# Four DMAs from the sync engine in place of four VectorE copies, for each tile's own weights in the band

## The diff under test

`own_bands` leaves VectorE and goes to the sync engine. There, each of the four copies is a DMA from `probT` to `band`, both on the chip: 32 partitions, and on each of them 16 pieces (one for every head) of 32 float32, which is 128 bytes; a piece starts every 256 bytes in the source and every 640 bytes in the destination. The semaphore `band_own` rises by 64 for each tile (four DMAs by 16), and its waits are restated in these counts. The sync engine's program had held only the weight loads of layers 2 to 5; it becomes a loop over the tiles in which these loads take their places. `values` on TensorE and `flip` on VectorE wait for `band_own` as before.

```diff
--- before.py
+++ after.py
@@ -429,14 +429,28 @@
 
             @block.sync
             def _(sp):
-                for layer in range(2, DEPTH):
-                    before = TILES * (layer - 1)
-                    sp.wait_ge(tables, layer - 1)
-                    st.load_gain(sp, layer)
-                    sp.wait_ge(v_proj, 2 * before)
-                    st.load_qkv(sp, layer)
-                    sp.wait_ge(x_done, before)
-                    st.load_rest(sp, layer)
+
+                def own_bands(n):
+                    sp.wait_ge(flipped, n + 1)
+                    if n == 0:
+                        sp.wait_ge(band_zeroed, 1)
+                    wait(sp, valued, 2 * (n - 1))
+                    for wd in range(P // W):
+                        rows = slice(W * wd, W * wd + W)
+                        sp.dma_start(band[rows, n % 2, :, W * wd:W * wd + W], probT[rows, :, 1, :]).then_inc(band_own, 16)
+
+                for n in range(SLOTS):
+                    own_bands(n)
+                    layer = (n + 3) // TILES + 1
+                    if n % TILES == 1 and 2 <= layer < DEPTH:
+                        sp.wait_ge(tables, layer - 1)
+                        st.load_gain(sp, layer)
+                        sp.wait_ge(v_proj, 2 * TILES * (layer - 1))
+                        st.load_qkv(sp, layer)
+                    layer = n // TILES + 1
+                    if n % TILES == 0 and 2 <= layer < DEPTH:
+                        sp.wait_ge(x_done, TILES * (layer - 1))
+                        st.load_rest(sp, layer)
 
             @block.tensor
             def _(pe):
@@ -499,7 +513,7 @@
                 def values(n, r):
 
                     if r == 0:
-                        pe.wait_ge(band_own, n + 1)
+                        pe.wait_ge(band_own, 64 * (n + 1))
                         pe.wait_ge(band_prev, P // W * (n + 1))
                         pe.wait_ge(v_out, 2 * min(n + 3, SLOTS))
                     else:
@@ -753,21 +767,10 @@
                 def flip(n):
 
                     dve.wait_ge(scaled, n + 1)
-                    wait(dve, band_own, n)
+                    wait(dve, band_own, 64 * n)
                     wait(dve, band_prev, P // W * n)
                     dve.transpose(probT[:, :, :, :].rearrange("p h w k -> p (h w k)"),
                                   prob[:, n % 2].rearrange("p h k -> p (h k)")).then_inc(flipped, 1)
-
-                def own_bands(n):
-
-                    dve.wait_ge(flipped, n + 1)
-                    if n == 0:
-                        dve.wait_ge(band_zeroed, 1)
-                    wait(dve, valued, 2 * (n - 1))
-                    for wd in range(P // W):
-                        rows = slice(W * wd, W * wd + W)
-                        last = dve.tensor_copy(band[rows, n % 2, :, W * wd:W * wd + W], probT[rows, :, 1, :])
-                    last.then_inc(band_own, 1)
 
                 def add_attention(n):
                     dve.wait_ge(wo_done, n + 1)
@@ -822,8 +825,6 @@
                         normalise(m, 1)
                     if tail:
                         scale_centred(m - 3)
-                    if live(m - 2):
-                        own_bands(m - 2)
                     if tail:
                         hidden(m - 3)
                     if head:
```

## The program it belongs to

```python
def local_attention(q, k, v):            # windows of 32 tokens, 16 heads of 64
    bq, bk, bv = (t.reshape(b, h, nw, w, d) for t in (q, k, v))
    bk2, bv2 = (look(bk), look(bv))      # each window sees the one before it, and itself
    ...
    sim = einsum('bhwie,bhwje->bhwij', bq, bk2) * QK_SCALE
    sim = where(mask, -finfo.max, sim)
    attn = softmax(sim, -1)
    return einsum('bhwij,bhwje->bhwie', attn, bv2)

for i in range(DEPTH):                   # DEPTH = 6
    x = attn_layer(shift_tokens(x), Wqkv[i], q_scale[i], k_scale[i], Wo[i]) + x
    x = ffn_layer(shift_tokens(x), ln_g[i], ln_b[i], W1[i], b1[i], W2[i], b2[i]) + x
```

## Where the time went without the edit

| | before |
|---|---|
| time, median of 2 runs | 715.53 us (714.99 to 716.08) |
| the profiled execution: its own time, its span | 717.11 us, 715.3 us |
| spans of the eight cores | 708.5 to 715.3 us |
| busy, share of the span: PE, DVE, ACT, POOL | 76%, 76%, 60%, 46% |
| VectorE copies into the band: count, busy, mean | 96, 85.7 us, 892 ns |
| ScalarE copies into the band: count, busy, mean | 96, 60.3 us, 628 ns |
| DMA packets, bytes in the whole kernel | 10585, 21.51 MB |

### Profiler output for the unedited kernel

How to read it: one execution, slowest core, us unless ns; L and a number is a source line. 1 busy time by engine, 2 the same in 40 slices (tenths; PEclk the granted TensorE clock), 3 DMA queues, 4 the chain that set the end, 5 groups by cost and what they waited for, 6 DMA issues and landing times. The chain is left out here.

```text
span 715.3 us, 15910 instructions; the slowest of 8 cores (708.5 to 715.3 us)
## 1 busy us (share of the span) xinstructions
PE 546.9 (76%) x6460; PEld 387.6 (54%) x6460; DVE 540.9 (76%) x833; ACT 428.4 (60%) x755; POOL 331.0 (46%) x203
## 2 busy tenths in 40 slices
PE   4357589877897778877789777888777866488883
PEld 3124366655676556665557655566655755265542
DVE  3545876898878988879987888887899542589943
ACT  3433474767657677657674666765767543246773
POOL 0095654555645556545655555664555210124330
PEclk9667887999879999999987999999999867589856
DMA  5900020000300004000040000100000000200001
GB/s 127 281 7 2 1 86 5 1 2 2 134 27 1 2 2 152 9 2 1 3 160 1 2 1 2 64 1 2 1 2 2 2 1 0 68 1 1 0 1 40
DMA packets 10585, 21.51 MB, mean 30 GB/s; under 512 B 2576, under 2 KB 6672, under 8 KB 9744
## 3 DMA queue, kind: packets, MB, share of 16 engines
q1 hardware_dynamic: 10512, 20.49, 9.0%
HBM read 20.36 MB, written 0.13 MB: 29 GB/s over the span
## 5 line engine op out<-in xcount | busy, mean ns | idle before, releaser
L867 POOL TENSOR_TENSOR wa_qkc<-wa_qkc,wa_qks 128x1024 f32<-128x1024 f32 x48 | 114.1, 2377 | 97.8 <-DVE wa_qkc L731 97.4
L861 POOL TENSOR_TENSOR wa_qks<-wa_qkn,wa_tab_s 128x512 f32<-128x512 f32 x96 | 125.9, 1335 | 55.7 <-DVE wa_qkn L722 55.7
L512 PE MATMUL wa_ps_vo<-wa_band,wa_v_sb 128*64 128x128 f32 x768 | 62.0, 312 | 45.1 <-DVE wa_band L769 45.1
L769 DVE COPY wa_band<-wa_probT 32x512 f32<-32x512 f32 x96 | 85.7, 892 | 1.0
L871 POOL TENSOR_TENSOR wa_prob<-wa_prob,wa_srec 128x1024 f32<-128x1024 f32 x24 | 45.7, 1904 | 87.4 <-DVE wa_srec L751 87.4
L716 DVE TENSOR_REDUCE wa_ssq<-wa_sq 128x16 f32<-128x1024 f32 x48 | 57.6, 1200 | 32.3 <-ACT wa_sq L596 32.3
L512 PEld LDWEIGHTS wa_ps_vo<-wa_band,wa_v_sb 128*64 128x64 f32 x768 | 49.3, 158 | 56.0 <-DVE wa_band L769 49.7
L628 ACT ACTIVATE wa_band<-wa_probT 32x512 f32<-32x512 f32 x96 | 60.3, 628 | 10.4 <-DVE wa_probT L758 8.0
L731 DVE TENSOR_TENSOR wa_qkc<-wa_qkn,wa_tab_c 128x1024 f32<-128x1024 f32 x48 | 65.4, 1363 | 0.1
L635 ACT ACTIVATE wa_o_sb<-wa_ps_vo 128x512 f32<-128x512 f32 x48 | 28.4, 592 | 59.2 <-PE wa_ps_vo L517 44.7
L543 PE MATMUL wa_ps_t<-wa_xn,st_up 128*128 128x128 f32 x144 | 25.5, 322 | 42.7 <-DVE wa_xn L785 38.8
(11 more groups left out here) (183 smaller groups left out, 1234.8 us busy)
## 6 DMA issues: line engine op xcount, KB each, us to landing
st_qkv<-in_w_qkv SPq DMA_DIRECT2D x6, 1024.0 KB, 5.8
st_qkv<-in_w_qkv SPq DMA_DIRECT2D x6, 512.0 KB, 6.7
st_o<-in_w_o SPq DMA_DIRECT2D x6, 512.0 KB, 4.6
st_up<-in_w_up SPq DMA_DIRECT2D x6, 384.0 KB, 5.2
st_down<-in_w_down SPq DMA_DIRECT2D x6, 192.0 KB, 5.1
st_gain<-in_qk_gain SPq DMA_DIRECT2D x6, 128.0 KB, 4.2
X<-in_x SPq DMA_DIRECT2D x4, 64.0 KB, 2.9
st_cos_t<-in_cos_t SPq DMA_DIRECT2D x1, 256.0 KB, 3.3
```

Of the source, the lines that this page charges most:

```text
L512: mm = pe.matmul(ps_vo[rows, P * p:P * p + P], v_sb[:, c, cols], band[:, n % 2, h, 0:P], start=(p == 0), stop=(c == 0), skip_group_check=True)
L769: last = dve.tensor_copy(band[rows, n % 2, :, W * wd:W * wd + W], probT[rows, :, 1, :])
L861: last = pool.tensor_tensor(qks[:, x, :, to], qkn[:, x, :, src], table, ALU.mult)
L867: pool.tensor_tensor(qkc[:, x], qkc[:, x], qks[:, x], ALU.add).then_inc(rotated, 1)
```

## Measured

New time over old: 0.9333, so faster.

| | before | after |
|---|---|---|
| time, median | 715.55 us (10 runs) | 668.79 us (11 runs) |
| ratio to before, 95% interval | | 0.9333 (0.9308 to 0.9359) |
| the profiled execution: its time, its span | 717.11 us, 715.3 us | 671.25 us, 669.1 us |
| busy: PE, DVE, ACT, POOL | 76%, 76%, 60%, 46% | 81%, 68%, 64%, 49% |
| first to last transpose of the softmax weights, 23 periods | 503.33 us, 21.88 us each | 455.51 us, 19.80 us each |

What follows compares the result with a forecast made beforehand. The prediction took an engine-to-engine chain with a 23.03 us period to bound the layer stack. A gain of 8.8 - 7.4 = 1.4 us over 24 periods gave 34 us, weight loads taking a little back: 683 us, range 662 to 745 us.

Steps and rivals of the forecast that it cites:

- the copies hold TensorE for 2.07 us and VectorE's hidden product too: In each period, VectorE's four copies keep TensorE idle 2.07 us before the values matmuls and delay VectorE's hidden product.
- The period of 23.03 us: Layer stack: the length of one period of the engine-to-engine chain, read from 299.47 to 322.50 us in the timeline before.
- TensorE gains all of its 2.07 us if the DMAs land within 6.7 us of the transpose: Values matmuls: full 2.07 us gain for landing by 6.7 us after the transpose, none at 8.8 us, a loss beyond.
- VectorE's 3.77 us go: VectorE in each period: the change takes 3.77 us of copies off this engine.
- The landing, put at 7.4 us: Band DMAs: 1.6 us plus 5.8 us for pieces at 45 ns gives 7.4 us, so 1.4 us gained a period.
- The slower side: Band DMAs: pieces at 98 ns land at 14.1 us, 5.3 us late, about 843 us; slower by over 2% had 0.28.
- Weight loads sharing the queue: DMA queue: weight loads share it in a few periods and take a little of the gain back.

## Looking back

### Why the prediction was right, and which of its steps were off

The kernel went from 715.55 to 668.79 us, 46.8 us faster. The main cause, shown by taking it apart: in each period the four VectorE copies held up two chains at once that were about equally long, TensorE's the longer one by about 0.7 us. One was TensorE's wait for the band ahead of the values matmuls (2.07 us), and the other was VectorE's own work, which ran without a gap through the copies, the hidden product, the cosines, the maxima, the finish and the shift of the scores. The DMAs took the copies out of both.

- With the band early but the four copies still made on VectorE (into a spare buffer), the kernel took 705.8 us: 9.9 us of the gain. In periods at the full clock it gained 0.69 of the 2.13 us of the whole change.
- With no copies on VectorE but the DMAs held back until the band came at about the time of before, it took 722.8 us at the least and 731.9 in the median: no gain. In periods at the full clock it took 21.37 us a period against 21.41 before, so the added time goes with more time at the lower clock.
- With both freed it took 668.8 us. Neither part is worth much alone; one period fell by 21.88 - 19.80 = 2.08 us in the mean of the profiled core, and from 21.41 to 19.28 us at the full clock.

Point by point:

- **That the copies hold TensorE for 2.07 us and VectorE's hidden product too**: right, in the trace before and in these runs. The period of 23.03 us from which the prediction started was one of those with a stretch at the lower clock; the mean was 21.88 us.
- **That TensorE gains all of its 2.07 us if the DMAs land within 6.7 us of the transpose**: the size was right (2.08 us a period measured), but the step leaned on TensorE alone. The sum had no term for VectorE's chain, which would have taken back most of it, had its work not left at the same time (705.8 us with the copies kept).
- **That VectorE's 3.77 us go**: only part of them had been on the path. With the copies gone VectorE waits 1.72 us for the up-projection, so about 3.77 - 1.72 = 2.05 us of them counted. Keeping two of the four copies, 2.89 us of work, cost 6.3 us against the 37.0 us of all four.
- **The landing, put at 7.4 us**: the mis-sized term, and the step that made the forecast too small (32.5 us for 46.8). It was made of 1.6 us and 128 pieces of 45 ns on each engine. A piece took 12.6 ns. In two kernels whose DMAs were issued later, so that TensorE waited for them in every tile, four DMAs landed 4.7 and 5.1 us after the first issue began in the tiles read. The issues came one after another, 0.64 us each where nothing slowed them, and in the second of the two a DMA took 2.6 us in the median from the beginning of its issue to its landing: 3 x 0.64 + 2.6 = 4.5 us; in the tile with 5.1 us the four issues took 3.50 us together. The issues, for which the sum had no term, took about half of it. In the changed kernel nothing waits for the landing, so the landing itself isn't seen. In one of its periods the DMA engines had moved the bytes of the four (262 KB, 67 GB/s for 3.9 us) 3.9 us after the first issue and moved nothing in the 2.0 us that followed; with a landing at 5.1 us the band came 1.5 us before TensorE wanted it, an estimate. So the gain was the whole wait and not 1.4 us of it.
- **The slower side, a piece of 128 bytes costing as much as a mean packet of 98 ns**: it did not occur, by the 12.6 ns. The danger itself was real: with the DMAs issued about 5 us later, and the band some 1.3 us later than before, the kernel took 786.5 us.
- **Weight loads sharing the queue**: the values matmuls waited for the new DMAs once in the profiled execution, in the first tile, 3.4 us. The two largest weight loads of a layer landed after 7.7 and 8.8 us in the median in place of 5.8 and 6.7 us, and in neither kernel did TensorE wait for one in the stack.

The Trainium skill ("DMA: Bandwidth & Descriptors", "Why small descriptors are slow (HBM only)") says that transfers within SBUF are spared the penalty of small descriptors. The 12.6 ns for a piece of 128 bytes from `probT` to `band` agree with it: 16 engines at that rate would move 128 x 16 / 12.6 = 163 bytes per ns. The 45 ns of the estimate had been scaled down from the packets of weight loads, which do not stay within SBUF.

### What to carry to other kernels

When one instruction delays two engines, follow both chains to the next point where they meet, and price the change by the shorter gain of the two; an engine with no idle time in the stretch is a bound of its own, even if the page blames another wait. Work taken off an engine is worth at most what exceeds the idle time that it uncovers (here 2.05 of 3.77 us; two copies exceeded it by 1.17 us and cost 0.58 us a period at the full clock). For a few small DMAs on the chip count the issues, one after another, and the landing of the last one, before the bytes: here 3 x 0.64 us and 2.6 us, 4.7 to 5.1 us as measured. They are free as long as this fits between the moment when the data is ready and the moment when it is wanted (here 6.6 us).

### What the runs showed of the hardware

**VectorE's copies were slow while GpSimd worked.** In the kernel before, four of them took 3.77 us in a period of the middle: the first two 1.50 and 1.38 us beside GpSimd's work, which ended at 308.28, and the last one 0.42 us behind it. In the last tile, where GpSimd had nothing to do, all four took 1.71 us.

```profile
305.61 2.67 POOL L861 TENSOR_TENSOR wa_qks<-wa_qkn,wa_tab_s 128x512 f32<-128x512 f32 x2
305.65 1.50 DVE L769 COPY wa_band<-wa_probT 32x512 f32<-32x512 f32 x1
...
307.17 1.38 DVE L769 COPY wa_band<-wa_probT 32x512 f32<-32x512 f32 x1
...
309.00 0.42 DVE L769 COPY wa_band<-wa_probT 32x512 f32<-32x512 f32 x1
...
585.09 1.71 DVE L769 COPY wa_band<-wa_probT 32x512 f32<-32x512 f32 x4
```

The Trainium skill ("SBUF — State Buffer", "Who interferes with whom") says that VectorE copies in a two-port mode share a port pair with GpSimd, and that one engine blocks the other while it holds it. The trace agrees with it as to the blocking: over the eight cores the 408 copies of the kernel before that met no GpSimd instruction took 406 to 425 ns, and the 184 that lay wholly beside one took 1495 ns in the median. No run took GpSimd's work away, so this is a match in time and not an isolated cause. At 1.71 us the four would have fitted into the 1.72 us for which VectorE waits in the changed kernel; no run tried it.

**The longest waits of TensorE went with the most time at the lower of its two clock levels (1.2 GHz), but the wait does not order the rest.** Between 60 and 540 us on the profiled core the granted clock was 0.93 before, where the values matmuls waited 45.1 us for the band in all, and 0.93 after, with 3.4 us. With the band held until about the time of before it was 0.90 with 38.2 us, and with the band some 1.3 us later than before 0.83 with 65.2 us. The last kernel took about 40 us more against before than the later band itself explains. Why the clock of the third lay below that of the first is open.
